# Two-part scatters of the slope diagonals, sent ahead of the moved rows

## The chip, the cores and the metric

The kernel runs on the 8 cores of one Trainium2 chip. Every core works on its own one of 8 sequences with its own copy of the weights, and the cores exchange nothing. The metric is the device time of an execution in microseconds, which is that of its slowest core. Engines: PE is TensorE, DVE VectorE, ACT ScalarE, POOL GpSimd, SP the SyncE queue that issues nearly all DMA transfers.

## What is computed

Each core computes one transformer block on x [1024, 128]: an attention that samples 33 positions around each token, and a mixture of experts. Cut to what matters:

```python
h = layernorm(x)                                   # [1024, 128], 8 heads of 16
wp = silu(h @ w_wave + b_wave).reshape(l, 3, H)
freq  = mean_h(sigmoid(wp[:, 0]) * 15 + 1)
phase = mean_h(tanh(wp[:, 1]) * 16)
decay = mean_h(sigmoid(wp[:, 2]) * 9.5 + 0.5)
sample_pos = centers + stride_grid * freq + phase  # stride_grid -16..16
idx, valid = clip(int(sample_pos), 0, l - 1), 0 <= sample_pos < l
values = h[idx]
qk = einsum(silu(h @ w_query + b_query), key_weight)            # one number per token and head
attn = softmax(qk * |stride| * freq / 4, masked) * exp(-|stride| * freq / decay)
out = sum_s(values * attn / sum(attn))
x = x + silu((out * se_gate(out)) @ w_out)
h2 = layernorm(x)                                  # shared expert + top 2 of 8 experts, hidden 512
x = x + shared(h2) + sum_e(gate_e * expert_e(h2))
```

## The kernel before

The sampling is turned into dense work. The 1024 tokens are cut into 16 windows of 64 queries (`NJ`, index j), two to a tile t of 128 tokens. A window needs 3 to 5 chunks of 128 source rows; a chunk of a window is a slot, and there are 72 (`SLOTS`; windows 0 to 3 begin at slots 0, 3, 7 and 11). Per slot:

- `exponent(n)` (L844): TensorE multiplies the window's `features` (128 partitions by source row) by its `diagonal` (128 by 512) in two matmuls. The features say how far a source row is from a query, once cut off at the top (VectorE, `top_features`, L1222) and once at the bottom (ScalarE, `bottom_features`, L638). Each fills 64 of the 128 partitions. The diagonal carries each query's slopes per head; only its diagonal blocks of 8 numbers are not zero.
- `exps(n)` (L628): ScalarE takes the exponential out of PSUM.
- `product(n)` (L864): 16 small matmuls per slot with the source rows, from `xn`, or from `moved`, copies of `xn` shifted by 8 or 72 rows (first needed in window 5).
- When both windows of a tile are done, VectorE `gather`s the tile into `mix` (L1281, L1282). After four tiles and the softmax denominators it scales the half (L1292), and TensorE starts on the gate of that half (L883).

TensorE issues exponents in groups of four and the four products of the group before behind them, so the first gather, after product 6, comes behind exponents 8 to 11. VectorE prepares the features of later windows, the sums of the softmax and weight remainders in an order fixed in `attention_plan`. Weights of the experts come in the first 20 us; the experts follow the attention.

The diagonals go through DRAM. At the start SP clears four areas of `diag_dram` with zeros (L401, L405; semaphores `cleared`, `cleared_odd`). `slopes` on VectorE writes `parts` for half of the tiles, high and low part (a) of the slopes up and down (f), and its last instruction is L1118 (`parts_ready`). `spread(t)` scatters tile t's slopes to the diagonal blocks in DRAM: four transfers (L380), one for each window b and f, of 64 x 2 pieces of 8 numbers. `load_diagonal(j)` (L428) reads a whole area, 512 KB, into one of `ND` = 3 buffers. An area serves every second tile, a buffer every third window; only the blocks are overwritten.

Since each f is scattered to its own half of the rows, `(b ^ f)`, the top features stand on partitions 0 to 63 for even windows and 64 to 127 for odd ones, and the bottom features on the other half.

SP's order is that of its code: after the loads of weights `move_rows` (four copies, L419 and L420, waiting for the normalised rows `xn_ready`), then the scatter of tile 0, loads 0 and 1, the scatter of tile 1, load 2, weights 8 and 9, and then by turns. SP issues in order: a wait holds all behind it.

Of the kernel before, what the change touches and what calls it, by code (L numbers as in the profile page):

```python
# [8 lines left out]
def build_program(nc, x, w_proj, vectors, w_se1, b_se1, w_se2, b_se2, w_out, w1, w2, gate_w, gates_dram, diag_dram, out):  # L9

    F32, F32R, BF16 = mybir.dt.float32, mybir.dt.float32r, mybir.dt.bfloat16
    U32, I16, U16 = mybir.dt.uint32, mybir.dt.int16, mybir.dt.uint16
    ALU = mybir.AluOpType
    ACT = mybir.ActivationFunctionType
# [3 lines left out]
    P = 128  # L18
# [10 lines left out]
    NH = NW // 3  # L29
# [8 lines left out]
    HB = P // 2  # L38
    NJ = L // HB
    SHIFTS = (0, (-LOW) % P, (HB - LOW) % P)  # L40

    def window(j):

        first, end = j * HB - LOW, j * HB + HIGH
        if first < 0:
            return 0, 0, 0, -(-end // P)
        if end > L:
            c = first // P
            return 0, c, c * P, NT - c
        copy = 1 if first % P == SHIFTS[1] else 2  # L50
        return copy, first // P, first, -(-(end - first) // P)
# [8 lines left out]
    NX, NF, ND, NRAW, NHID = 5, 4, 3, 8, 4  # L60
# [32 lines left out]
    with ctx:  # L93
# [60 lines left out]
        parts = sb("parts", [P, NT, 2, 2, NH], F32R)  # L154
# [28 lines left out]
        away = halves[:, 7:9].bitcast(BF16)  # L183
# [9 lines left out]
        features = operands[:, 0:NF * WMAX].rearrange("p (k w) -> p k w", k=NF)  # L193
        diagonal = operands[:, NF * WMAX:NF * WMAX + ND * 2 * NH * HB].rearrange("p (k n) -> p k n", k=ND)
# [65 lines left out]
        s = {n: sem(n) for n in names}  # L260
        x_loaded = (s["x_loaded_0"], s["x_loaded_1"])
        gates_loaded = (s["gates_loaded_0"], s["gates_loaded_1"])
        parts_out = (s["parts_out_even"], s["parts_out_odd"])
# [109 lines left out]
        def spread(eng, t):  # L373

            for b in range(2):
                for f in range(2):
                    row = (2 * (t % 2) + b) * P + (b ^ f) * HB
                    to = bass.AP(tensor=diag_dram.tensor, offset=row * 2 * NH * HB,
                                 ap=[[2 * NH * HB + NH, HB], [NH * HB, 2], [1, NH]])
                    eng.dma_start(to, parts[b * HB:(b + 1) * HB, t, :, f, :].bitcast(F32)  # L380
                                  ).then_inc(parts_out[t % 2], 16)

        with nc.Block(no_gpsimd_drain=True) as block:

            @block.sync
            def _(sp):

                sp.dma_start(x_in[:, 0:NTH], x_dram[:, 0:NTH, :]).then_inc(x_loaded[0], 16)
                sp.dma_start(proj_w[:], w_proj).then_inc(s["proj_loaded"], 16)

                def load_weights(n):
                    g = USE[n]
                    src = w1[:, g, :] if g <= NE else w2[:, g - NE - 1, :]
                    if NRAW <= n < NSTAGED:

                        weights_low_done(sp, n - NRAW)
                    sp.dma_start(raw[n], src).then_inc(raw_loaded[n], 16)

                sp.wait_ge(s["zeroed"], 1)
                for r in range(2):  # L400
                    sp.dma_start(diag_dram[r], diagonal[:, 0].bitcast(F32)).then_inc(s["cleared"], 16)  # L401
                for n in range(FIRST_RAWS):
                    load_weights(n)
                for r in range(2, 4):
                    sp.dma_start(diag_dram[r], diagonal[:, ND - 1].bitcast(F32)).then_inc(s["cleared_odd"], 16)  # L405
                small = [(se1_w[:], w_se1), (se2_w[:], w_se2), (out_w[:], w_out), (gate_wT[:], gate_w),
                         (se1_b[:, 0:1], b_se1.rearrange("(p a) -> p a", a=1)),
                         (se2_b[:, 0:1], b_se2.rearrange("(p a) -> p a", a=1))]
                for dst, src in small:
                    sp.dma_start(dst, src).then_inc(s["small_loaded"], 16)  # L410
                for n in range(FIRST_RAWS, NRAW):
                    load_weights(n)

                def move_rows():

                    sp.wait_ge(s["xn_ready"], 2)
                    for a in range(2):
                        r = SHIFTS[a + 1]
                        sp.dma_start(moved[0:P - r, a], xn[r:P, 0:NT - 1]).then_inc(s["rows_moved"], 16)  # L419
                        sp.dma_start(moved[P - r:P, a], xn[0:r, 1:NT]).then_inc(s["rows_moved"], 16)  # L420

                def load_diagonal(j):

                    t = j // 2
                    sp.wait_ge(parts_out[t % 2], 64 * (t // 2 + 1))
                    if j >= ND:
                        sp.wait_ge(s["exponents"], SLOTS_BEFORE[j - ND + 1])
                    sp.dma_start(diagonal[:, j % ND].bitcast(F32), diag_dram[2 * (t % 2) + j % 2]  # L428
                                 ).then_inc(diag_loaded[j % ND], 16)

                move_rows()
                sp.wait_ge(s["cleared"], 32)
                sp.wait_ge(s["parts_ready"], 1)
                spread(sp, 0)
                load_diagonal(0)
                load_diagonal(1)
                sp.wait_ge(s["cleared_odd"], 32)
                spread(sp, 1)
                for j in range(2, NJ):
                    if j % 2 and (j + 1) // 2 < NT:  # L440
                        t = (j + 1) // 2
                        if t == NTH:
                            sp.wait_ge(s["parts_ready"], 2)
                        for used in (2 * t - 4, 2 * t - 3):
                            sp.wait_ge(diag_loaded[used % ND], 16 * (used // ND + 1))
                        spread(sp, t)
                    load_diagonal(j)
                    if j == 2:
                        for n in range(NRAW, NSTAGED):
                            load_weights(n)  # L450


                sp.wait_ge(s["wide_ready"], 2)
                for n in range(NSTAGED, NSTAGED + OF_SUMS):
                    load_weights(n)
                for hf in range(2):
                    sp.wait_ge(s["gatesT_ready"], hf + 1)
                    sp.dma_start(gates_dram[hf], gatesT[:, hf]).then_inc(s["gates_stored"], 16)
                    sp.wait_ge(s["gates_stored"], 16 * (hf + 1))
                    for e in range(NE):  # L460
                        m = hf * NE + e + 1
                        if m > 2:

                            sp.wait_ge(s["down_read"], m - 1)
                        sp.dma_start(gate_wide[:, m % 2], gates_dram[hf, e].partition_broadcast(P)
                                     ).then_inc(gates_loaded[m % 2], 16)
                        if m == 2:

                            sp.wait_ge(s["mixed_slot"], NS)
                            for n in range(NSTAGED + OF_SUMS, NG):  # L470
                                load_weights(n)


                sp.wait_ge(s["summed"], NE)
                sp.dma_start(out[:, 0:HALF], acc[:, 0:HALF]).then_inc(s["stored"], 16)
                for i, part in enumerate(LAST_PARTS):
                    sp.wait_ge(s["summed_last"], i + 1)
                    sp.dma_start(out[:, part], acc[:, part]).then_inc(s["stored"], 16)
                sp.wait_ge(s["stored"], 16 * (1 + len(LAST_PARTS)))
# [89 lines left out]
            def _(act):  # L569
# [60 lines left out]

                def bottom_features(j):

                    w, own, other = (slice(0, window(j)[3] * P), slice(j % 2 * HB, (j % 2 + 1) * HB),
                                     slice((1 - j % 2) * HB, (2 - j % 2) * HB))
                    act.wait_ge(s["away_ready"], j // 2 + 1)
                    if j >= NF:
                        act.wait_ge(s["exponents"], SLOTS_BEFORE[j - NF + 1])
                    nc.scalar.activation(features[other, j % NF, w], away[own, j // 2 % 2, w], ACT.Identity,  # L638
                                         bias=less_kmin[own, j // 2:j // 2 + 1]).then_inc(s["bottom_ready"], 1)

                def envelopes():
# [344 lines left out]
            def _(dve):  # L986
# [228 lines left out]
                def top_features(j):  # L1215

                    w, own = slice(0, window(j)[3] * P), slice(j % 2 * HB, (j % 2 + 1) * HB)
                    dve.wait_ge(s["away_ready"], j // 2 + 1)
                    if j >= NF:

                        dve.wait_ge(s["exponents"], SLOTS_BEFORE[j - NF + 1])
                    V.tensor_scalar(features[own, j % NF, w], away[own, j // 2 % 2, w], kmax[own, j // 2:j // 2 + 1], 0.0,  # L1222
                                    ALU.subtract, ALU.min).then_inc(s["top_ready"], 1)

                ROUND = (0, "stride", "kept", "place", "size", 1, "half steps", "missed", "apart", "away")
# [256 lines left out]
```

## Time and profile before

| | us |
|---|---|
| time, median of 3 runs (221.89 to 223.76) | 222.58 |
| profiled execution, its time | 224.65 |
| its slowest core (1), span | 223.0 |
| its other cores, spans | 217.5 to 219.6 |
| PE busy on core 1 | 203.5 (91%) |
| DVE busy | 160.5 (72%) |
| ACT busy | 157.5 (71%) |
| POOL busy | 57.1 (26%) |
| DMA, mean | 99 GB/s |

The span runs from the first to the last instruction of a core; the execution's time is that of the slowest core and what lies around its span. The rows further down come from the same execution. Start times are counted from the span's start, an idle time in brackets stands behind the row in front of which it lies, with what ended it. `operands` is the buffer that holds features and diagonals at this stage. DMA issues of SP appear as SPq with the time SP was taken up by the issue, not that of the transfer. On PE the numbers behind x count 128 x 512 matmuls: two per slot at L844.

### The profile page before, as it was taken

The numbers are of one execution on the slowest core, as the hardware profiler recorded it, in microseconds if no ns is written. First come the engines' busy times: TensorE is split into PE (matmuls) and PEld (weight loads), VectorE is DVE, ScalarE is ACT, GpSimd is POOL, SyncE is SP. The second block draws the span as 40 slices with busy tenths as digits, with TensorE's granted clock in tenths as the row PEclk, the third lists the DMA queues.
The fourth block names the chain that finished last, engine by engine and source line by source line (L and its number), as shares of the span: only waits on it lengthen the run. The fifth ranks groups of instructions, "written<-read, shape, count | busy, mean of one in ns | idle before, by whom it ended". The sixth has DMA issues, their size and how long they took to land.

```text
span 223.0 us, 4879 instructions; the slowest of 8 cores (217.5 to 223.0 us)
## 1 busy us (share of the span) xinstructions
PE 203.5 (91%) x1317; PEld 148.4 (67%) x1317; DVE 160.5 (72%) x405; ACT 157.5 (71%) x291; POOL 57.1 (26%) x53
## 2 busy tenths in 40 slices
PE   6997955769999899979899999999999999999993
PEld 2964423547777546657568668888887888888882
DVE  6635787848878874796559679999888556666662
ACT  2357384976999476978397777779578777777760
POOL 4306020210202100200023455477222303333332
PEclk9999796988999999999999999999999999999999
DMA  4999515665445323220347011011110311111301
GB/s 141 256 262 215 157 31 182 193 190 148 142 111 186 95 99 95 97 91 9 64 157 255 0 49 49 16 36 47 47 50 3 96 47 51 47 47 47 96 3 47
DMA packets 15053, 22.03 MB, mean 99 GB/s; under 512 B 6146, under 2 KB 7715, under 8 KB 15027
## 3 DMA queue, kind: packets, MB, share of 16 engines
q1 hardware_dynamic: 14497, 21.45, 33.6%
q10 hardware_dynamic: 530, 0.26, 0.4%
q8 instruction: 12, 0.20, 0.4%
q14 instruction: 14, 0.11, 0.2%
HBM read 18.01 MB, written 2.79 MB: 93 GB/s over the span
## 4 chain that ended last, share of the span: by engine, by line
PE 74%; SPq 6%; DMA 5%; DVE 5%; issue 5%; ACT 3%; DVEq 0%; POOL 0%; ACTq 0%; POOLq 0%
PE bank L844 10%; PE bank L931 8%; PE bank L947 8%; PE bank L953 8%; PE bank L952 8%; PE bank L932 7%; PE bank L933 7%; PE bank L864 6%; DMA diagonals<-parts 3%; SPq L380 3%; DMA operands<-diagonals 2%; PE bank L763 2%; PE bank L769 2%; PE bank L794 1%; PE bank L887 1%
## 5 line engine op out<-in xcount | busy, mean ns | idle before, releaser
L1363 DVE TENSOR_TENSOR operands<-weightT,operands 128x512 fp32r<-128x512 f32 x72 | 57.6, 810 | 24.7 <-ACT operands L708 23.2
L704 ACT ACTIVATE weightT<-bank 128x512 f32<-128x512 f32 x72 | 43.5, 604 | 19.1 <-PE bank L933 18.4
L844 PE MATMUL bank<-operands 128*128 128x512 f32 x144 | 41.5, 424 | 8.2 <-DMA operands<-diagonals 6.7
L708 ACT ACTIVATE operands<-bank 128x512 fp32r<-128x512 f32 x72 | 43.2, 600 | 0.0
L551 POOL TENSOR_TENSOR acc<-acc,work 128x512 f32<-128x512 f32 x15 | 27.2, 1814 | 54.8 <-DVE work L1386 54.6
L844 PEld LDWEIGHTS bank<-operands 128*128 128x128 f32 x144 | 26.4, 197 | 20.4 <-issue 16.0
L931 PE MATMUL bank<-xT_hi,w_hi 128*128 128x512 f32 x72 | 29.3, 407 | 0.5 <-ACT operands L708 0.5
L952 PE MATMUL bank<-operands,w_hi 128*128 128x512 f32 x72 | 28.7, 398 | 0.0
L947 PE MATMUL bank<-operands,w_hi 128*128 128x512 f32 x72 | 28.6, 397 | 0.0
L932 PE MATMUL bank<-xT_lo,w_hi 128*128 128x512 f32 x72 | 28.5, 397 | 0.0
L933 PE MATMUL bank<-xT_hi,w_lo 128*128 128x512 f32 x72 | 28.5, 396 | 0.0
L953 PE MATMUL bank<-operands,w_lo 128*128 128x512 f32 x72 | 28.5, 396 | 0.0
L628 ACT ACTIVATE weightT<-bank 128x512 f32<-128x512 f32 x42 | 23.2, 593 | 4.7 <-PE bank L844 4.2
L538 POOL TENSOR_SCALAR work<-columns,token 128x640 int16<-128x640 int16 (+1 forms) x6 | 7.1, 1182 | 48.8 <-DVE work L1189 48.8
L931 PEld LDWEIGHTS bank<-xT_hi,w_hi 128*128 128x128 f32 x72 | 13.6, 188 | 5.7 <-issue 2.8
L947 PEld LDWEIGHTS bank<-operands,w_hi 128*128 128x128 f32 x72 | 13.5, 188 | 3.5 <-issue 0.3
L933 PEld LDWEIGHTS bank<-xT_hi,w_lo 128*128 128x128 f32 x72 | 13.6, 188 | 3.3
L952 PEld LDWEIGHTS bank<-operands,w_hi 128*128 128x128 f32 x72 | 13.6, 189 | 3.2
L953 PEld LDWEIGHTS bank<-operands,w_lo 128*128 128x128 f32 x72 | 13.6, 189 | 3.2
L932 PEld LDWEIGHTS bank<-xT_lo,w_hi 128*128 128x128 f32 x72 | 13.6, 188 | 2.9
L628 ACT ACTIVATE acc<-bank 128x512 f32<-128x512 f32 x20 | 11.2, 596 | 4.3 <-PE bank L844 3.5
L515 POOL TENSOR_TENSOR w_lo<-sums,w_hi 128x512 fp32r<-128x512 f32 x4 | 5.8, 1461 | 28.1 <-DVE w_hi L1392 28.1
(223 smaller groups left out, 300.4 us busy)
## 6 DMA issues: line engine op xcount, KB each, us to landing
operands<-diagonals SPq DMA_DIRECT2D x16, 512.0 KB, 3.9
work<-gates_by_expert SPq DMA_DIRECT2D x16, 256.0 KB, 3.2
stage<-in_w SPq DMA_DIRECT2D x10, 256.0 KB, 8.5
diagonals<-operands SPq DMA_DIRECT2D x4, 512.0 KB, 9.1
sums<-in_w SPq DMA_DIRECT2D x4, 256.0 KB, 5.0
moved<-in_w SPq DMA_DIRECT2D x3, 256.0 KB, 4.5
diagonals<-parts SPq DMA_DIRECT2D x32, 4.0 KB, 2.5
moved<-xn SPq DMA_DIRECT2D x1, 420.0 KB
```

The lines of the kernel that those rows point to most:

```text
L551: G.tensor_tensor(acc[:, half], acc[:, half], scaled[:, m % 2], ALU.add).then_inc(s["summed"], 1)
L628: nc.scalar.activation(weight_slots[n % len(weight_slots)], turn[n % NX][:], ACT.Exp).then_inc(s["weights_ready"], 1)
L704: nc.scalar.activation(hid[:, n % NHID], ups[n % len(ups)][:], ACT.Silu)
L708: nc.scalar.activation(hid_hi[:, m % 2, k], ups[n % len(ups)][:], ACT.Silu).then_inc(s["hidden_hi"], 1)
L844: ins = nc.tensor.matmul(turn[n % NX][:], features[:, j % NF, cols], diagonal[:, j % ND, a * NH * HB:(a + 1) * NH * HB], start=a == 0, sto ...
L931: nc.tensor.matmul(ps, w_hi[:, e, units], xT_hi[:, half], start=True, stop=False)
L932: nc.tensor.matmul(ps, w_hi[:, e, units], xT_lo[:, half], start=False, stop=False)
L933: nc.tensor.matmul(ps, w_lo[:, e, units], xT_hi[:, half], start=False, stop=True).then_inc(s["up_done"], 1)
L947: nc.tensor.matmul(ps, w_hi[:, g, units], hi, start=k == 0, stop=False)
L952: nc.tensor.matmul(ps, w_hi[:, g, units], lo, start=False, stop=False)
L953: nc.tensor.matmul(ps, w_lo[:, g, units], hi, start=False, stop=k == NHC - 1).then_inc(s["down_done"], 1)
L1363: V.tensor_tensor(hid_lo[:, m % 2, k], hid[:, n % NHID], hid_hi[:, m % 2, k].bitcast(F32), ALU.subtract).then_inc(s["hidden_lo"], 1)
```

## The change

Three things change together.

1. The layout in DRAM. A window's area is now [2 (a), 128 rows, 512] instead of [128 rows, 2, 512], and f = 0 goes to rows 0 to 63 in every window. So one transfer can scatter both f of a window: `spread` issues two transfers of 64 x 4 pieces in place of four of 64 x 2. `load_diagonal` reads each partition's 4 KB as two pieces of 2 KB.
2. The features follow: top features on partitions 0 to 63, bottom features on 64 to 127, in all windows. For odd windows VectorE thus reads partitions 64 to 127 and writes 0 to 63; before, it wrote where it read. ScalarE crosses in the even windows only; before, it crossed in all.
3. SP's order: the scatters of tiles 0 and 1, then loads 0, 1 and 2, then the moved rows; the first wait takes in `cleared_odd`.

```diff
--- before.py
+++ after.py
         def spread(eng, t):
 
             for b in range(2):
-                for f in range(2):
-                    row = (2 * (t % 2) + b) * P + (b ^ f) * HB
-                    to = bass.AP(tensor=diag_dram.tensor, offset=row * 2 * NH * HB,
-                                 ap=[[2 * NH * HB + NH, HB], [NH * HB, 2], [1, NH]])
-                    eng.dma_start(to, parts[b * HB:(b + 1) * HB, t, :, f, :].bitcast(F32)
-                                  ).then_inc(parts_out[t % 2], 16)
+                to = bass.AP(tensor=diag_dram.tensor, offset=(2 * (t % 2) + b) * 2 * P * NH * HB,
+                             ap=[[NH * HB + NH, HB], [HB * NH * HB, 4], [1, NH]])
+                eng.dma_start(to, parts[b * HB:(b + 1) * HB, t].rearrange("p a f h -> p (a f) h").bitcast(F32)
+                              ).then_inc(parts_out[t % 2], 16)
...
-                    sp.wait_ge(parts_out[t % 2], 64 * (t // 2 + 1))
+                    sp.wait_ge(parts_out[t % 2], 32 * (t // 2 + 1))
                     if j >= ND:
                         sp.wait_ge(s["exponents"], SLOTS_BEFORE[j - ND + 1])
-                    sp.dma_start(diagonal[:, j % ND].bitcast(F32), diag_dram[2 * (t % 2) + j % 2]
+                    src = bass.AP(tensor=diag_dram.tensor, offset=(2 * (t % 2) + j % 2) * 2 * P * NH * HB,
+                                  ap=[[NH * HB, P], [P * NH * HB, 2], [1, NH * HB]])
+                    sp.dma_start(diagonal[:, j % ND].rearrange("p (a n) -> p a n", a=2).bitcast(F32), src
                                  ).then_inc(diag_loaded[j % ND], 16)
 
-                move_rows()
                 sp.wait_ge(s["cleared"], 32)
+                sp.wait_ge(s["cleared_odd"], 32)
                 sp.wait_ge(s["parts_ready"], 1)
                 spread(sp, 0)
-                load_diagonal(0)
-                load_diagonal(1)
-                sp.wait_ge(s["cleared_odd"], 32)
                 spread(sp, 1)
-                for j in range(2, NJ):
+                for j in range(3):
+                    load_diagonal(j)
+                move_rows()
+                for j in range(3, NJ):
...
-                    if j == 2:
+                    if j == 3:
                         for n in range(NRAW, NSTAGED):
                             load_weights(n)
...
-                    nc.scalar.activation(features[other, j % NF, w], away[own, j // 2 % 2, w], ACT.Identity,
+                    nc.scalar.activation(features[HB:P, j % NF, w], away[own, j // 2 % 2, w], ACT.Identity,
...
-                    V.tensor_scalar(features[own, j % NF, w], away[own, j // 2 % 2, w], kmax[own, j // 2:j // 2 + 1], 0.0,
+                    V.tensor_scalar(features[0:HB, j % NF, w], away[own, j // 2 % 2, w], kmax[own, j // 2:j // 2 + 1], 0.0,
                                     ALU.subtract, ALU.min).then_inc(s["top_ready"], 1)
```

On SP, the queue that issues the transfers, the stretch from the moved rows (`moved`) to the third scatter (`diagonals<-parts`), before; `operands<-diagonals` are the loads, `stage` the weights 8 and 9:

```order
L419 DMA moved<-xn 8x896 [waits xn_ready]
L420 DMA moved<-xn 120x896
L419 DMA moved<-xn 72x896
L420 DMA moved<-xn 56x896
L380 DMA diagonals<-parts 64x2x8 [waits cleared,parts_ready]
L380 DMA diagonals<-parts 64x2x8 x3
L428 DMA operands<-diagonals 128x1024 [waits parts_out_even] x2
L380 DMA diagonals<-parts 64x2x8 [waits cleared_odd]
L380 DMA diagonals<-parts 64x2x8 x3
L428 DMA operands<-diagonals 128x1024 [waits parts_out_odd]
L397 DMA stage<-in_w 128x512 [waits weights_lo_first] x2
```

The same stretch of SP in the changed kernel, down to the weights:

```order
L378 DMA diagonals<-parts 64x4x8 [waits cleared,cleared_odd,parts_ready]
L378 DMA diagonals<-parts 64x4x8 x3
L428 DMA operands<-diagonals 128x2x512 [waits parts_out_even] x2
L428 DMA operands<-diagonals 128x2x512 [waits parts_out_odd]
L417 DMA moved<-xn 8x896 [waits xn_ready]
L418 DMA moved<-xn 120x896
L417 DMA moved<-xn 72x896
L418 DMA moved<-xn 56x896
L378 DMA diagonals<-parts 64x4x8 [waits diag_loaded_0,diag_loaded_1]
L378 DMA diagonals<-parts 64x4x8
L428 DMA operands<-diagonals 128x2x512 [waits parts_out_odd,exponents]
L395 DMA stage<-in_w 128x512 [waits weights_lo_first] x2
```

The four moved rows went from in front of the first scatter to behind load 2; scatter 1 moved ahead of loads 0 and 1; the scatter of tile 2 now stands ahead of load 3 and of the weights. On the other engines each instruction keeps its place.

## Rows read from the trace of the kernel before

**Rows 1.** Chain of waits, core 1, 18 to 60 us: start, length (us), what

```profile
24.47 1.00 SPq L420
...
28.24 2.55 DMA diagonals<-parts
...
34.29 4.80 DMA diagonals<-parts
...
43.35 4.63 DMA operands<-diagonals
```

**Rows 2.** Timeline of VectorE, core 1: start, length, work [idle before it, released by]

```profile
23.53 0.18 DVE L1118 TENSOR_TENSOR parts<-slope_down,parts 128x32 fp32r<-128x32 f32 x1
...
50.54 0.35 DVE L1281 TENSOR_SCALAR mix<-bank,parity 128x128 f32<-128x128 f32 x1 [3.15 <-PE bank L864]
...
57.80 0.35 DVE L1281 TENSOR_SCALAR mix<-bank,parity 128x128 f32<-128x128 f32 x1 [0.75 <-PE bank L864]
...
66.65 0.35 DVE L1281 TENSOR_SCALAR mix<-bank,parity 128x128 f32<-128x128 f32 x1 [0.54 <-PE bank L864]
...
77.24 0.69 DVE L1292 TENSOR_TENSOR mix<-mix,bank 128x512 f32<-128x512 f32 x1
```

**Rows 3.** Timeline of TensorE, core 1: its first exponents and two waits

```profile
35.63 4.15 PE L844 MATMUL bank<-operands 128*128 128x512 f32 x10 [3.45 <-DMA operands<-diagonals]
...
42.82 0.70 PE L844 MATMUL bank<-operands 128*128 128x512 f32 x2 [1.21 <-DMA operands<-diagonals]
...
48.22 0.74 PE L844 MATMUL bank<-operands 128*128 128x512 f32 x2 [2.07 <-DMA operands<-diagonals]
```

**Rows 4.** Timelines of core 7: VectorE's two rows, TensorE at slot 11

```profile
24.67 0.18 DVE L1118 TENSOR_TENSOR parts<-slope_down,parts 128x32 fp32r<-128x32 f32 x1
...
73.84 0.69 DVE L1292 TENSOR_TENSOR mix<-mix,bank 128x512 f32<-128x512 f32 x1
...
45.90 0.70 PE L844 MATMUL bank<-operands 128*128 128x512 f32 x2 [0.68 <-DMA operands<-diagonals]
```

**Rows 5.** Timelines of VectorE: core 2 (two rows), then core 3 (two rows)

```profile
21.91 0.18 DVE L1118 TENSOR_TENSOR parts<-slope_down,parts 128x32 fp32r<-128x32 f32 x1
...
71.71 0.69 DVE L1292 TENSOR_TENSOR mix<-mix,bank 128x512 f32<-128x512 f32 x1
...
22.05 0.18 DVE L1118 TENSOR_TENSOR parts<-slope_down,parts 128x32 fp32r<-128x32 f32 x1
...
73.05 0.69 DVE L1292 TENSOR_TENSOR mix<-mix,bank 128x512 f32<-128x512 f32 x1
```

**Rows 6.** Spans and granted clocks of four cores

```profile
core 1: 223.0 us, clock 0.977
core 2: 217.5 us, clock 0.969
core 3: 218.8 us, clock 0.966
...
core 7: 219.6 us, clock 0.991
```

**Rows 7.** `diagonals`: issues (ns) and landing (us); then landing of loads into `operands`

```profile
L380 SPq DMA_DIRECT2D diagonals<-parts x32: 578/592/1282, 25.6 to 82.7; - x32
...
L405 SPq DMA_DIRECT2D diagonals<-operands x2: 429/430/430, 8.0 to 8.4; - x2
...
DMA to landing us min/median/max: 1.8/3.4/11.9
...
DMA to landing us min/median/max: 3.4/4.4/7.1
```

**Rows 8.** Timeline of ScalarE, core 1: bottom features of windows 0 and 1

```profile
32.90 1.36 ACT L638 ACTIVATE operands<-work,less_kmin 64x384 fp32r<-64x384 bf16 x2
```

**Rows 9.** Groups by form, core 1, 20 to 80 us: busy us, mean ns

```profile
L1222 DVE TENSOR_SCALAR operands<-work,token 64x640 fp32r<-64x640 bf16 x9 | 4.9, 548 | 0.3 <-PE bank L844 0.2
...
L638 ACT ACTIVATE operands<-work,less_kmin 64x640 fp32r<-64x640 bf16 x8 | 6.6, 829 | 0.2
```

More of the change, by code:

```diff
@@ L631, in bottom_features @@
                 def bottom_features(j):
-                    w, own, other = (slice(0, window(j)[3] * P), slice(j % 2 * HB, (j % 2 + 1) * HB),
-                                     slice((1 - j % 2) * HB, (2 - j % 2) * HB))
+                    w, own = slice(0, window(j)[3] * P), slice(j % 2 * HB, (j % 2 + 1) * HB)
                     act.wait_ge(s["away_ready"], j // 2 + 1)
```

## The prediction, before the changed kernel was run

> **What bounds the kernel now.** I read four views: the spans of the cores, the chain that ended last on the slowest core, TensorE's timeline at its waits, and VectorE's timeline between two of its instructions. Times are those of the profiled execution: its slowest core spans 223.0 us and the execution took 224.65 us, so 1.65 us lie outside the span. The median of the three runs is 222.58 us, 2.07 us less than the profiled one.
>
> On core 1 the chain of waits [rows 1] shows what the change aims at. VectorE has the first slopes (`parts`) ready at 23.53 + 0.18 = 23.71 [rows 2], but SP is issuing the last of the four copies of moved rows until 24.47 + 1.00 = 25.47, and only then starts on the scatter. The last of four scatters lands 2.55 us after its issue, then the loads go out. The scatter of tile 1 is issued behind loads 0 and 1 and takes 4.80 us to land, the load of window 3 takes 4.63 us. TensorE waits three times for a loaded diagonal: 3.45, 1.21 and 2.07 us, 6.73 in all, with its first exponent at 35.63 and slot 11 (the first of window 3) at 48.22 [rows 3].
>
> It is not 6.7 us of span, though. VectorE's row L1118 (parts ready) and its row L1292 (first half of `mix` ready, for which TensorE waits) frame the stretch. From L1118 to L1292 core 1 takes 77.24 - 23.53 = 53.71 us [rows 2], core 7 takes 73.84 - 24.67 = 49.17 [rows 4], core 2 49.80 and core 3 51.00 [rows 5]. What follows L1292 is the same everywhere: 223.0 - 77.24 = 145.76 on core 1, 219.6 - 73.84 = 145.76 on core 7, 145.79 and 145.75 on cores 2 and 3 [rows 2, 4, 5, 6]. On core 1 VectorE waits for TensorE at three gathers in that stretch, 3.15 + 0.75 + 0.54 = 4.44 us [rows 2], and 53.71 - 4.44 = 49.27 is core 7's number again. So 49.17 us is VectorE's own work from the slopes to `mix`. A core's span is: its time of L1118 + 49.17 + its VectorE waits + 145.76. TensorE's waits count only as far as they make VectorE wait: 4.54 on core 1, 1.83 on core 3, 0.63 on core 2, nothing on core 7, although core 7's TensorE also waited 0.68 for a diagonal [rows 4].
>
> **The change part by part.** *Order on SP.* Before L1118 nothing changes on any engine, so each core's L1118 stays. The new first wait also needs `cleared_odd`; those clears are issued by 8.4, and the slowest landing of any transfer of this tensor is 11.9 us [rows 7], so 20.3 at the latest: no wait. From 23.71 on: two scatters of tile 0 and two of tile 1. I bound the new form (twice the elements) by 0.59 us, the median now, and 1.28, the longest row [rows 7]; it is nearest to the old form, so I take 0.6 to 1.2. Tile 0 is then issued by 24.9 to 26.3, lands 2.55 later [rows 1], loads 0 and 1 go out at 27.5 to 28.9 instead of 30.85, and at 4.6 us they are there by 32.1 to 33.5. ScalarE's bottom features of window 0 end at 32.90 + 1.36 / 2, about 33.6 [rows 8]: this is what the first exponent waits for next, so it starts at 33.65 and not 35.63. Load 2 goes out at 28.7 to 31.4 and no longer waits behind a 4.80 us scatter, which removes the 1.21.
>
> *The moved rows* now stand in front of scatter 2 and load 3: four issues of at most 1.00 each [rows 1] end by 32.4 to 35.4, scatter 2 by 33.6 to 38.0. Load 3 also needs the exponents of window 0: 33.65 plus three slots at 0.83, the pace of the ten matmuls in 4.15 behind the first wait [rows 3], is 36.1. So it goes out at 36.1 to 38.0. With 4.63 us [rows 1] it lands at 40.7 to 42.6; with the longest landing of any load, 7.1 [rows 7], at 45.1. Products need moved rows only from window 5 on, far later.
>
> *Is that soon enough?* Core 7 is the witness: its TensorE passed slot 11 at 45.90 - 24.67 = 21.2 us after L1118 and VectorE never waited [rows 4]; on core 1 it was 48.22 - 23.53 = 24.7. With the change core 1 is at slot 11 after 33.65 - 23.53 + (48.22 - 35.63 - 1.21 - 2.07) = 19.4 us, still counting its slow stretch; load 3 lands 17.2 to 19.1 us after L1118, at the very worst 21.6. So the waits of VectorE go on every core, 4.4 to 4.5 us on core 1, 1.8 on core 3. TensorE would then run ahead, wait for ScalarE and VectorE, and might fall to 1.2 GHz behind that wait: the ten exponent matmuls behind the wait of 3.45 us took 0.415 each [rows 3]. Eight at that pace are 3.3 us, at most half of it, 1.7, more than at 2.4 GHz; against a lead of 21.2 - 19.4 = 1.8 us I book 0 to 0.3.
>
> *Half the scatters.* In steady state each tile costs SP two issues less, 1.2 us, or nothing if an issue doubles. TensorE has no wait for a diagonal after 48.22, so this is hidden either way by the lead that each load has. *Loads in pieces of half the size*: bounds 3.4 and 7.1 us to landing [rows 7]; I take the present times, hidden likewise.
>
> *Features.* VectorE's odd windows now read partitions 64 to 127 and write 0 to 63. VectorE has no such row now. Its straight form takes 548 ns for 640 elements; ScalarE crosses halves in every window now and takes 829 [rows 9]. Lower bound: no change, since the element count is the same and that already fills the time. Upper: as ScalarE, 0.28 more in each of the five odd windows up to L1292 (1, 3, 5, 7, 9), 1.4 us straight onto the bound. I take 0, by the row of the same engine.
> The Trainium skill, "Vector Engine (DVE) Microarchitecture Reference", section 3.8, has an instruction of 33 to 64 partitions write to either half of the partitions by its output routing, which would add nothing: by that rule the sum stays at 221.3, by ScalarE's row it would be 222.7. No run here shows it yet.
>
> *Sum.* Profiled execution: core 1 becomes 23.53 + 49.17 + 145.76 = 218.5, but core 7 stays at 219.6 and is now the slowest: 219.6 + 1.65 = 221.25, so 3.4 us less of the 4.5. In the median run, 222.58, the slowest core spans 220.93. A core as late as core 7 with the mean wait of cores 2 and 3, 1.23 us, gives 24.67 + 49.17 + 1.23 + 145.76 + 1.65 = 222.48, which is that run. Without the wait: 221.25, I say 221.3, 0.6% below the median.
>
> **The rivals.**
> 1. *The latest core has nothing to lose.* The wait is largest where the scatter met other transfers, the lateness comes from before L1118. If the slowest core is usually one like core 7, the time stays near 222.5. For it: core 7 exactly [rows 4]. Against: 222.58 is 1.3 above what core 7 alone gives.
> 2. *The waits decide.* If most runs are slow by a core like core 1 and the latest start is nearer its 23.53, the result is 23.53 + 49.17 + 145.76 + 1.65 = 220.1. For it: the slowest of eight here was core 1, and the three runs spread by 1.9 us. Against: one of eight cores starts at 24.67.
> 3. *Slower: the crossed features.* They lie on the engine that bounds the stretch. At ScalarE's price 222.7, within 1%. It decides from 0.7 us a window, each at over 1.2 us: 221.3 + 5 x 0.7 = 224.8. Nothing in the rows comes near that.
> 4. *Load 3 late behind the moved rows*, so that the wait is only moved: at the worst bound 21.6 - 21.2 = 0.4 us, 221.7.
> 5. *The scatters gain nothing on the first exponent* because a double scatter takes double: worst first load 28.9 + 7.1 = 36.0, half a microsecond later than now, but slot 11 is still at 21.8 and VectorE's wait shrinks to about 0.6: 221.9.
>
> **How the numbers follow.** A 1% difference, about what a measurement of this kernel can tell from none, is 220.35 on one side and 224.81 on the other. Forecast 0.48 (220.4 to 222.0); rival 1 0.17; rival 2 0.22, nearly all below 220.35; rival 3 0.06, of which 0.05 above 224.8; rivals 4 and 5 0.07 together. Faster by over 1%: 0.24; within: 0.70; slower: 0.06. The range runs from a little below rival 2 to a little above rival 1 and rival 3's ScalarE price: 219.5 to 223.0.
>
> **What would show it.** In the changed profile: the first scatter on SP directly after L1118; TensorE's first exponent about 10 us after it on core 1's pattern and released by ScalarE's features; no wait of TensorE for a diagonal at slots 7 and 11; no wait of VectorE at the first three gathers; L1118 to L1292 about 49.2 us on all cores, 145.8 behind it; the slowest core being the one with the latest L1118. Wrong would be: 49.2 grown by the odd windows' rows (over 0.55 us), a wait for load 3, or a later L1118.

## The result and the profile after

| | before | changed |
|---|---|---|
| time, median (20 runs each) | 222.50 us | 221.55 us (220.62 to 222.7) |
| ratio of the changed kernel to the one before | | 0.9964, 95% interval 0.9946 to 0.9981 |
| profiled execution | 224.65 us | 221.54 us |
| its slowest core, span | 223.0 us (core 1) | 219.9 us (core 0) |

It is 0.4% faster, within the 1% that the prediction called no change, and 0.25 us above the predicted 221.3. Run again on two chips beside other kernels it measured 0.9942 and 0.9946 (below), so about half a per cent is a fair size. Some executions run slow as a whole, with the cores of one die granted a lower clock: ratios and intervals here and below leave them out, medians don't.

The spans and granted clocks of the cores; [rows 6] had 217.5 to 223.0:

```profile
core 0: 219.9 us, clock 0.982
core 1: 218.1 us, clock 0.984
...
core 5: 218.4 us, clock 0.984
core 6: 218.6 us, clock 0.992
core 7: 217.0 us, clock 0.976
```

SyncE's timeline on core 0, the counterpart of the first pieces of the chain in [rows 1]:

```profile
24.39 2.67 SPq L378 DMA_DIRECT2D diagonals<-parts  x4
27.17 2.76 SPq L428 DMA_DIRECT2D operands<-diagonals  x3
30.02 0.81 SPq L417 DMA_DIRECT2D moved<-xn  x1
...
34.85 1.32 SPq L378 DMA_DIRECT2D diagonals<-parts  x2
36.33 0.49 SPq L428 DMA_DIRECT2D operands<-diagonals  x1
```

Four scatters take SP 2.67 us, 0.67 each, and the first load follows at once: the last landing of tile 0 is over by then. Load 3 goes out at 36.33, 12.2 us behind the slopes (24.13, below). On core 1 before, it was 43.35 [rows 1] less 23.53 [rows 2], 19.8.

VectorE's timeline on core 0, the rows that answer to [rows 2]: the parts, the four gathers of the first half, and `mix` (L1117, L1280 and L1291 are now the lines of L1118, L1281 and L1292):

```profile
24.13 0.19 DVE L1117 TENSOR_TENSOR parts<-slope_down,parts 128x32 fp32r<-128x32 f32 x1
...
47.93 0.34 DVE L1280 TENSOR_SCALAR mix<-bank,parity 128x128 f32<-128x128 f32 x1
...
54.50 0.33 DVE L1280 TENSOR_SCALAR mix<-bank,parity 128x128 f32<-128x128 f32 x1
...
62.72 0.34 DVE L1280 TENSOR_SCALAR mix<-bank,parity 128x128 f32<-128x128 f32 x1
...
72.34 0.33 DVE L1280 TENSOR_SCALAR mix<-bank,parity 128x128 f32<-128x128 f32 x1
...
73.30 0.69 DVE L1291 TENSOR_TENSOR mix<-mix,bank 128x512 f32<-128x512 f32 x1
```

No bracket is left: VectorE waits for TensorE at no gather. From the parts to `mix` core 0 takes 73.30 - 24.13 = 49.17 us, to the hundredth the 49.17 that core 7 had before [rows 4]. I call this stretch the frame. On the eight cores it is 49.15 to 49.28, where it was 49.17 to 53.71.

TensorE's timeline on core 0: the first exponents, slot 11, and the end of the frame with the gate product (L882) and what follows:

```profile
33.52 3.78 PE L843 MATMUL bank<-operands 128*128 128x512 f32 x10 [2.45 <-DMA operands<-diagonals]
...
43.90 0.70 PE L843 MATMUL bank<-operands 128*128 128x512 f32 x2 [1.31 <-DMA operands<-diagonals]
45.59 2.11 PE L843 MATMUL bank<-operands 128*128 128x512 f32 x8
...
74.14 1.02 PE L882 MATMUL bank<-mix,se_w 128*32 128x512 f32 x2 [2.09 <-DVE mix L1291]
75.09 3.49 PE L843 MATMUL bank<-operands 128*128 128x512 f32 x8
```

Two of the three waits of [rows 3] are still here, shorter, and cost nothing, since slot 11 starts 43.90 - 24.13 = 19.8 us behind the slopes. New is the last row: eight matmuls take 3.49 us behind a wait of 2.09. Windows of core 0 behind the first exponents' wait and there (busy us and count of PE, PEld, DVE, ACT and POOL, then granted clock, DMA share, GB/s):

```profile
36.00:38.00 2.00, 2.00 (x10) 1.71 (x8) 1.73 (x7) 1.95 (x4) 0.00 (x0) 0.53 0.97 239
...
70.00:72.00 2.00, 2.00 (x37) 1.32 (x35) 1.90 (x4) 1.69 (x3) 0.00 (x0) 1.00 0.47 79
72.00:74.00 2.00, 0.04 (x4) 0.00 (x0) 1.90 (x6) 0.10 (x1) 0.47 (x1) 1.00 0.50 183
...
76.00:78.00 2.00, 2.00 (x7) 1.43 (x5) 1.32 (x4) 2.00 (x5) 0.00 (x0) 0.50 0.01 5
```

TensorE is idle from 72 to 74 and is granted 0.50, the 1.2 GHz level, from 76 to 78. Behind the wait of 2.45 us at the first exponents it was near that level too (0.53 from 36 to 38), without making VectorE wait. The tail behind `mix` is 219.9 - 73.30 = 146.60 us on core 0, where [rows 6] and [rows 2, 4] gave 145.76. Cores 2 and 3 have 146.59 and 146.62, the other five 145.71 to 145.80. The wait was 2.07 to 2.10 us on cores 0, 2, 3, 6 and 7, but only three of those five lost the clock.

### The profile page after: what moved, and what is told of

Its sections match the earlier page's. It is cut to its first block, busy times and chain, and to the rows that moved or that the text cites. A ratio compares the mean times of both kernels' runs of the same rounds, so it can differ in the third digit from the quotient of the medians.

```text
span 219.9 us, 4863 instructions; the slowest of 8 cores (216.7 to 219.9 us)
## 1 busy us (share of the span) xinstructions
PE 201.6 (92%) x1317; PEld 147.4 (67%) x1317; DVE 160.8 (73%) x405; ACT 156.7 (71%) x291; POOL 57.2 (26%) x53
## 4 chain that ended last, share of the span: by engine, by line
PE 76%; DVE 11%; issue 6%; ACT 2%; DMA 2%; DVEq 1%; ACTq 0%
PE bank L843 12%; PE bank L930 8%; PE bank L946 8%; PE bank L952 8%; PE bank L951 8%; PE bank L931 7%; PE bank L932 7%; PE bank L863 7%; DMA x_in<-in_x 2%; PE bank L762 2%; PE bank L793 1%; DVE work L1196 1%; PE bank L886 1%; PE bank L882 1%; PE bank L891 1%
## 5 line engine op out<-in xcount | busy, mean ns | idle before, releaser
L637 ACT ACTIVATE operands<-work,less_kmin 64x640 fp32r<-64x640 bf16 (+2 forms) x16 | 12.4, 774 | 3.6 <-DVE work L1212 3.0
```

## The experiments

Kernels on the same chip share their runs of the kernel before. Frames are those of the profiled execution: the range over the eight cores, and the mean.

| kernel | chip | median, us | before, us | ratio, 95% interval | frames, us (mean) |
|---|---|---|---|---|---|
| e1_order_only | A | 222.73 | 223.28 | 0.9993 (0.9970 to 1.0016) | 49.15 to 51.73 (49.97) |
| e2_two_part_only | A | 223.10 | 223.28 | 0.9975 (0.9948 to 1.0001) | 49.16 to 52.13 (50.37) |
| e3_filled_wait | A | 221.96 | 223.28 | 0.9941 (0.9911 to 0.9970) | 49.14 to 49.74 (49.27) |
| e4_exponents_in_wait | A | 223.30 | 223.28 | 1.0005 (0.9968 to 1.0042) | 49.14 to 49.28 (49.19) |
| a1_changed_again | B | 220.59 | 222.07 | 0.9942 (0.9923 to 0.9962) | 49.13 to 49.33 (49.20) |
| f3_filled_again | B | 220.56 | 222.07 | 0.9941 (0.9918 to 0.9965) | 49.12 to 49.21 (49.16) |
| g1_order_only_again | C | 221.80 | 222.07 | 0.9997 (0.9971 to 1.0024) | 49.44 to 50.81 (50.21) |
| g2_two_part_again | C | 221.39 | 222.07 | 0.9984 (0.9960 to 1.0008) | 49.14 to 51.07 (49.55) |
| g3_changed_third | C | 220.67 | 222.07 | 0.9946 (0.9927 to 0.9966) | 49.15 to 49.77 (49.24) |
| g4_scatter1_behind_loads | C | 222.86 | 222.07 | 1.0035 (1.0014 to 1.0056) | 49.35 to 53.13 (51.57) |

Two more, e5 and e6, ran once each on chip B, so their times carry no interval.

### The order alone and the scatters alone

```diff
 # order only: from the kernel before
-move_rows()
 sp.wait_ge(s["cleared"], 32)
+sp.wait_ge(s["cleared_odd"], 32)
 sp.wait_ge(s["parts_ready"], 1)
 spread(sp, 0)
-load_diagonal(0)
-load_diagonal(1)
-sp.wait_ge(s["cleared_odd"], 32)
 spread(sp, 1)
-for j in range(2, NJ):
+for j in range(3):
+    load_diagonal(j)
+move_rows()
+for j in range(3, NJ):
 ...
-    if j == 2:
+    if j == 3:
         for n in range(NRAW, NSTAGED):
             load_weights(n)
```

> Only SP's order is changed: four-part scatters and features as before. My theory (VectorE's 49.2 us from L1118 to L1292 bound the stretch once TensorE is early enough): eight scatters of 0.6 us in front of the loads put load 0 out about 1.2 us later than in the changed kernel, slot 11 comes at 20 to 21 us after L1118, which is still enough: 49.2 us on all cores, no VectorE wait, time 221.3 to 221.8, ratio to the kernel before about 0.996. Rival (halving the scatters carries the gain): VectorE waits of 0.5 us and more on most cores, time about 222.3, ratio near 1.

> Only the layout is changed: scatters in two parts and features on fixed halves, moved rows ahead of the scatter and loads 0 and 1 ahead of the scatter of tile 1, as before. My theory (the order carries the gain): load 0 goes out 1.2 us earlier than before and load 2 about 2.4 us earlier, so the waits shrink but stay where they were long: VectorE waits of 0 to 2 us, time 221.8 to 222.4. Rival (halving carries it): 49.2 us on all cores, 221.5. Rival for the features: if VectorE's crossed windows cost something, L1118 to L1292 is over 49.3 us on cores without a wait.

The second kernel takes this order back out of the changed one and keeps all the rest. Both theories missed: with the order alone VectorE waited up to 2.6 us and the ratio stayed near 1, as its rival had it; with the scatters alone it waited up to 3.0 us. Neither half gave a difference that its interval can tell from none, so both were run again beside the changed kernel, on one chip:

> SP's new order with the four-part scatters and the layout of before, now beside the changed kernel on one chip. The first such run gave a ratio to the kernel before of 0.9993 and frames of 49.15 to 51.73 us. Theory (the order pays only if the scatters are few, since eight of them hold SP for 5.2 to 6.0 us ahead of the first load): ratio 0.997 to 1.000, mean frame 49.7 to 50.1, clearly behind the changed kernel. Rival (the order does it all, the first run was noise): the same ratio as the changed kernel within 0.001, mean frame 49.2 to 49.4.

> Two-part scatters, the new layout and features, with SP's order of before, beside the changed kernel on one chip. The first such run gave 0.9975 and frames of 49.16 to 52.13. Theory (the moved rows ahead of the scatters and load 2 behind scatter 1 still cost VectorE waits): ratio 0.997 to 0.999, mean frame 49.9 to 50.6. Rival (the halved scatters do it all): within 0.001 of the changed kernel, mean frame 49.2 to 49.4.

> The changed kernel itself, beside its two halves on one chip. Both theories: ratio 0.994 to 0.9965 and a frame of 49.1 to 49.4 on all cores.

The changed kernel is 0.9946 there, its halves are 0.9997 and 0.9984, both in the range of their theories. The "order does it all" rival falls. "The scatters do it all" falls less clearly: the intervals of g2 and g3 still overlap between 0.9960 and 0.9966, but the medians are 0.72 us apart. The mean frame of g2 (49.55) lies between its theory (49.9 to 50.6) and the rival (49.2 to 49.4): five of its cores have no wait left, core 7 has a frame of 51.07. Its first load goes out 5.7 to 7.2 us behind the slopes, since the moved rows are still ahead of the scatter, and load 3 at 15.0 to 17.1.

Why does the order alone not pay? SP's timeline and TensorE's first exponents of g1_order_only_again, core 4 (slopes at 21.85):

```profile
22.11 5.76 SPq L380 DMA_DIRECT2D diagonals<-parts  x8
27.98 1.80 SPq L428 DMA_DIRECT2D operands<-diagonals  x3
...
38.14 0.49 SPq L428 DMA_DIRECT2D operands<-diagonals  x1
```

```profile
33.60 4.60 PE L844 MATMUL bank<-operands 128*128 128x512 f32 x10 [4.80 <-DMA operands<-diagonals]
```

Eight transfers, the two tiles in four parts each, hold SP for 5.76 us (5.1 to 5.2 on the other cores), against 2.67 for the four of the changed kernel that carry the same bytes: 0.72 (0.64 to 0.66) and 0.67 us each. The issue is paid per transfer. The first load goes out 6.1 us behind the slopes (5.5 to 5.6 on the others) instead of 3.0. On this core the first exponent waits 4.80 us, and what is behind it runs slow too: 4.60 us for ten matmuls, against 2.53 on core 5 of the changed kernel. Load 3 leaves 16.3 us behind the slopes.

### Scatter 1 behind the loads

```diff
 # from the changed kernel
 spread(sp, 0)
-spread(sp, 1)
-for j in range(3):
-    load_diagonal(j)
+load_diagonal(0)
+load_diagonal(1)
+spread(sp, 1)
+load_diagonal(2)
 move_rows()
```

> The changed kernel with the scatter of tile 1 put back behind loads 0 and 1; the moved rows stay behind load 2. Theory (what matters is that the moved rows no longer stand ahead of the first scatter; scatter 1 has slack): two issues less ahead of the first load, so loads 0 and 1 go out about 1.3 us earlier, load 2 about 3 us later, load 3 at 14 to 15.5 us behind the slopes instead of 12.2 and landed by 20, still ahead of 21.2; frames 49.1 to 49.5, ratio within 0.001 of the changed kernel. Rival (both first scatters must be ahead): slots 7 and 11 wait over 2 us for their diagonals, VectorE waits at the gathers on two or more cores, mean frame 49.7 or more, ratio 0.002 or more above the changed kernel.

Two small transfers decide all of the gain and more: the changed kernel with them moved behind two loads is slower than the kernel before, by 0.35%, and 0.9% behind the changed one. The theory that scatter 1 has slack fell, and the rival's waits, frames and ratio came. VectorE waits for TensorE 1.4 to 4.0 us on seven cores and 0.17 on core 7. Its chain of waits on core 5 (slopes at 21.73) shows the reason:

```profile
22.74 1.91 DMA diagonals<-parts
24.71 0.39 SPq L428
25.19 0.42 SPq L428
25.66 0.59 SPq L378
26.30 5.78 DMA diagonals<-parts
32.13 0.37 SPq L428
32.60 0.80 SPq L417
...
38.47 5.83 DMA operands<-diagonals
```

A transfer of the same form lands in 1.91 us ahead of the loads and in 5.78 behind two loads of 512 KB; on the eight cores it is 1.91 to 2.04 and 4.33 to 5.83. SP stands still meanwhile, since load 2 waits for that landing, and the four moved rows, scatter 2 and load 3 are queued behind load 2. Load 3 leaves at 38.47, 16.7 us behind the slopes, and is there at 44.3, 22.6 behind them. The Trainium skill, "DMA: Bandwidth & Descriptors", section "Queues, rings and completion order", has each DMA engine consume the descriptors that SyncE's queue gives it in ring order; 1.91 against 5.78 us agrees. That the order on the queue makes the difference, and not the load on the engines at that time, is argued: the scatter was not tried on another queue.

TensorE's timeline on core 2 of this kernel (slopes at 22.06) adds a second point:

```profile
42.67 1.19 PE L844 MATMUL bank<-operands 128*128 128x512 f32 x2 [4.10 <-DMA operands<-diagonals]
45.66 3.20 PE L844 MATMUL bank<-operands 128*128 128x512 f32 x8
```

Slot 11 starts 42.67 - 22.06 = 20.6 us behind the slopes, before the 21.2 that the prediction took as soon enough, and yet VectorE waits 0.67 at its second gather:

```profile
53.16 0.35 DVE L1281 TENSOR_SCALAR mix<-bank,parity 128x128 f32<-128x128 f32 x1 [0.67 <-PE bank L864]
```

Behind its idle 4.10 us TensorE is granted 0.50, the 1.2 GHz level, from 42 to 48:

```profile
42.00:44.00 2.00, 1.33 (x6) 0.70 (x10) 1.68 (x10) 0.08 (x1) 0.00 (x0) 0.50 0.95 295
...
46.00:48.00 2.00, 2.00 (x6) 1.52 (x6) 1.89 (x5) 1.44 (x5) 0.88 (x1) 0.50 0.66 211
```

Ten matmuls take 1.19 + 3.20 us there, against 0.70 + 2.11 on core 0 of the changed kernel behind a wait of 1.31: 1.6 us more. A long wait can be paid once as a wait and again as clock.

### The moved rows further back

```diff
 for j in range(3):
     load_diagonal(j)
-move_rows()
 ...
     if j == 3:
         for n in range(NRAW, NSTAGED):
             load_weights(n)
+        move_rows()
```

> The changed kernel with the moved rows behind load 3 and weights 8 and 9 instead of in front of scatter 2. Theory (the moved rows cost nothing where they stand, since load 3 has time): TensorE's wait for load 3, 0.9 to 2.2 us on several cores of the changed kernel, gets shorter by 1 to 2 us, VectorE's 49.2 us stay, time unchanged within 0.3 us. Rival (load 3 behind the moved rows costs): the stretch gets shorter than 49.1 us. Products need the moved rows from window 5 on; if they come too late there, a wait at L863 shows it.

One execution, 221.44 us, frames 49.15 to 51.95 (mean 49.77). TensorE's wait for load 3 is gone on seven cores, as expected, but VectorE's 49.2 us did not stay, nor did they get shorter as the rival had it. On cores 4, 6 and 7 TensorE waits for load 4 instead (0.29, 1.64 and 0.59 us); core 6's timeline of TensorE, at slot 16:

```profile
51.27 2.09 PE L843 MATMUL bank<-operands 128*128 128x512 f32 x8 [1.64 <-DMA operands<-diagonals]
```

Load 4 now stands behind the four rows. Core 6 has the frame of 51.95, but not by load 4 alone: its TensorE had waited 2.75 us for load 1, which took 9.27 us to land, and 1.89 for load 3. One execution can't rank the times. It shows that a part of the wait moves on to the next load.

### Does VectorE bound the stretch?

```diff
+for n in range(EARLY, NSTAGED):
+    G.memset(w_lo[:, USE[n], :].bitcast(F32), 0.0)
 ...
-    V.tensor_tensor(w_lo[:, USE[n], :], raw[n], w_hi[:, USE[n], :].bitcast(F32),
+    V.tensor_tensor(w_lo[:, USE[n], 0:8], raw[n][:, 0:8], w_hi[:, USE[n], 0:8].bitcast(F32),
```

> The changed kernel with three weight remainders of VectorE (L1258, 0.68, 0.69 and 1.20 us in the kernel before) cut to 8 of 512 columns; the rest of them is zero, so that part of the experts' result is left out. Theory (VectorE's own work is the bound from L1117 to L1291): the stretch falls from 49.2 to about 47.0 us plus what VectorE then waits for TensorE; TensorE has 2.1 us of lead at L882 on the better cores, so 47.0 to 47.8. Rival (TensorE or ScalarE is as near: VectorE's new lead turns into waits at the gathers): 48.7 to 49.2.

This kernel leaves out 504 of 512 columns of three weight remainders, so its result is not that of the block; GpSimd fills them with zeros, which is work that the changed kernel doesn't have.

The frames fell to 48.00 to 49.32 us, mean 48.39, between theory and rival, and the one time is 219.37. So VectorE's work does set the frame, as the constant 49.17 says. But the mean fell by 0.8, not by 1.4 to 2.2. The three rows got shorter by 1.6 us only (core 6: from 0.68, 0.69 and 1.21 to 0.15, 0.16 and 0.68), and TensorE comes next: core 1's timeline of VectorE has

```profile
60.34 0.35 DVE L1282 TENSOR_SCALAR mix<-bank,parity 128x128 f32<-128x128 f32 x1 [1.07 <-PE bank L865]
```

There TensorE stands about 1.1 us behind VectorE; on five cores the wait at this gather is 0.17 to 0.23, on the other three 0.74 to 1.07.

### The clock behind the gate's wait

```diff
 # e3 and f3: ahead of the gate product, four matmuls that nobody reads
+if hf == 0:
+    for _ in range(4):
+        nc.tensor.matmul(turn[44 % NX][:], features[:, 9 % NF, 3 * P:4 * P],
+                         diagonal[:, 9 % ND, 0:NH * HB], start=True, stop=True)
```

> The changed kernel with four matmuls of 512 columns, about 1.0 us, whose result is overwritten, in front of TensorE's wait for mix (L882, 1.1 to 2.1 us long). It computes the same. In the profile of the changed kernel three of eight cores show 146.6 us behind L1291 where the others and the kernel before show 145.75, and on core 0 the granted clock is 0.50 at 76 to 78 us, behind a wait of 2.09 us. Theory (the wait of 2.1 us costs the clock): with the wait cut to 0.1 to 1.1 us no core drops there, 145.75 on all, the mean span of a core 0.3 to 0.5 us less, time about 221.0. Rival (the 0.85 us come from the transfers or from ScalarE's place): 146.6 stays on some cores, 221.5.

> The changed kernel once more, on the same chip as the filled wait, the kernel with less work on VectorE and the kernel with the moved rows later. Theory (waits of VectorE gone, tail sometimes 0.85 us longer by the clock): 49.2 us from L1118 to L1291 on all cores, behind it 0.8 to 0.9 us more on some of the cores with a wait of 2.1 us at L882 and on none with 1.1 us, ratio to the kernel before 0.994 to 0.998. Rival (the ratio of 0.9964 was that of one chip): above 0.999.

> The changed kernel with four overwritten matmuls in front of TensorE's wait for mix, again, now beside the changed kernel on one chip. Theory (the long wait costs the clock on a part of the cores): mean span of a core 0.2 to 0.5 us below the changed kernel's, no core at 1.2 GHz in the 8 us behind L1291, ratio 0.001 to 0.002 lower than the changed kernel's. Rival (no effect in the time, since the slowest core is seldom one that loses the clock there): mean span and time equal within 0.1 us.

With the wait filled no core was at the low level in the 8 us behind `mix`, in either run. Core 0's TensorE in e3_filled_wait:

```profile
70.60 1.19 PE L883 MATMUL bank<-operands 128*128 128x512 f32 x4
71.79 1.02 PE L886 MATMUL bank<-mix,se_w 128*32 128x512 f32 x2
72.74 1.65 PE L843 MATMUL bank<-operands 128*128 128x512 f32 x6
```

In a1 the wait of 2.1 us cost clock on cores 3, 4 and 5 (tails 146.67 to 146.91) and not on cores 0 and 2 (145.81, 145.70). Filling it made no difference in time: 220.56 against 220.59, ratios 0.9941 and 0.9942, as the rival had it. In a1 the slowest cores were 0 and 6, which had lost no clock. So the two equal ratios fit a cost that lies mostly on cores that are not the slowest. In the execution of the result's section the slowest core had the loss; a filled wait was not run on that chip.

```diff
 # e4: the gate product behind exponent 46 instead of ahead
+if n == 46:
+    post(0, 1)
 ...
-if n[0] == "pe":
+if n[0] == "pe" and n[1] != 1:
```

> The changed kernel with TensorE's gate product of the first half (L882) put behind exponents 44 to 46 instead of in front of exponent 44, so that the wait for mix is filled with 1.5 us of work that has to be done anyway. Theory (TensorE's lead is useless only because it waits in order): the wait falls to 0 to 0.6 us, the clock stays up, and what follows L1291 gets shorter than 145.75 by up to 1 us where TensorE is what the rest waits for: time 220 to 221. Rival (behind L1291 the chain of ScalarE and VectorE sets the pace of the first half's gate, TensorE's earlier work only becomes a later wait): 145.75 as with the filled wait, 221.0. Against both: L882 is late by what exponents 44 to 46 overrun, and every step of the chain with it, up to 0.5 us more.

All theories missed: the frames stayed (table), but the ratio is 1.0005 where e3 on the same chip has 0.9941, and the tails reached 149.44 us on core 3. The wait at `mix` shrank, but another of the same length stands behind it; TensorE's timeline on core 3:

```profile
72.89 1.02 PE L882 MATMUL bank<-mix,se_w 128*32 128x512 f32 x2 [0.46 <-DVE mix L1293]
75.94 0.70 PE L843 MATMUL bank<-operands 128*128 128x512 f32 x2 [2.02 <-ACT weightT L628]
...
80.01 3.78 PE L843 MATMUL bank<-operands 128*128 128x512 f32 x8
```

ScalarE frees a bank late, TensorE waits 2.02 us, and eight matmuls further on take 3.78. Core 3 is granted 0.50 to 0.51 from 78 to 84 us, core 6 0.50 (tail 148.07), core 4 0.52 from 76 to 78 (147.14). Core 5 has the same 2.02 us and no slow matmuls behind it, and a tail of 145.77.

On this chip cores 0 to 3 showed tails of 147.3 to 148.3 us in e1, e2 and e3 too, without a lost clock behind `mix`. Windows of e3_filled_wait, core 0 first, then core 5:

```profile
142.00:144.00 2.00, 2.00 (x9) 1.64 (x8) 1.78 (x4) 1.41 (x3) 1.63 (x2) 0.81 0.00 0
...
142.00:144.00 2.00, 2.00 (x10) 1.61 (x9) 1.82 (x4) 1.68 (x4) 1.30 (x2) 1.00 0.00 0
```

All of cores 0 to 3 are granted 0.81 from 118 to 122 and from 140 to 146 us, cores 4 to 7 are not. This is far behind the changed stretch and falls in e1 and e2 just as well; why these cores are granted less is open.

## Why the prediction came out as it did

**The sum of a core.** "VectorE's own work from the slopes to `mix`" is 49.17 us plus its waits: right, on all eight cores here (49.15 to 49.28) and in a1 (49.13 to 49.33). In g3 core 4 still waits 0.70 and has 49.77.

**The waits of VectorE go**: right on all cores but that one. What goes with them is the early load 3: 11.5 to 13.1 us behind the slopes on the eight cores (predicted 12.6 to 14.5), 15 or more in g1, g2 and g4. On core 4 of g3 the bound on landings failed, 7.1 us for the longest. Its chain of waits has load 1, and its TensorE waits for it at slot 3:

```profile
25.15 9.43 DMA operands<-diagonals
...
34.81 1.25 PE L843 MATMUL bank<-operands 128*128 128x512 f32 x4 [3.19 <-DMA operands<-diagonals]
```

Scatter 2 waits for that landing too (the order list has it), so load 3 left at 14.6 us. The prediction had counted neither a landing of 9.43 nor scatter 2's wait for it.

**Scatter issues**, bounded at 0.59 and 1.28 us: 0.67 on core 0 and 0.66 on core 5, at the low end.

**First exponent.** Predicted 10.1 us behind the slopes, released by ScalarE's features. Core 5's timeline of TensorE (slopes at 23.48):

```profile
33.94 2.53 PE L843 MATMUL bank<-operands 128*128 128x512 f32 x10 [1.58 <-ACT operands L637]
...
43.54 0.70 PE L843 MATMUL bank<-operands 128*128 128x512 f32 x2 [2.16 <-DMA operands<-diagonals]
```

10.5 us, released as said, as on five more cores (8.2 to 10.5 us). On cores 0 and 2 it was a load after all, at 9.4 and 8.8 us: there the features were ready before the load.

**"No wait of TensorE for a diagonal at slots 7 and 11": wrong.** Cores 0, 3 and 5 wait 1.31, 0.85 and 2.16 us at slot 11. TensorE reaches it earlier, and load 3 of core 5 took 7.66 us to land, over the 7.1 of [rows 7]. The chain of waits of core 5 has that load:

```profile
35.64 7.66 DMA operands<-diagonals
```

It is harmless: 20.1 us behind the slopes on core 5. The deadline of 21.2 holds for short waits only: g4 broke it at 20.6 with a wait of 4.10.

**"What follows is the same everywhere", 145.76: the term that was mis-sized.** It was 146.6 on three cores, among them the slowest. The prediction booked a clock loss of 0 to 0.3 us behind the first exponents. The clock did fall there on core 0 (ten matmuls in 3.78 us, against 2.53 on core 5), but that cost VectorE nothing. The loss that counted fell behind the wait at L882, which grew from 1.04 to 1.46 us before to as much as 2.10. That it grows because TensorE is done earlier and VectorE isn't is argued, not tried apart. It costs 0.84 us where it strikes: 24.13 + 49.17 + 145.76 + 1.65 = 220.71 would have been this execution, and it took 221.54. That the time still came out near the forecast of 221.25 is in part luck: the latest start was 24.13 instead of 24.67, which gave back 0.54 of the 0.84. Tails without a lost clock are not quite one number either: 145.68 to 146.37 in a1, f3 and g3.

**Load 2 freed from scatter 1**, priced as "removes the 1.21": right in direction, far too small. g4 shows it to be worth 0.9% in this order, because the wait holds the moved rows and load 3 too. The 4.80 us of [rows 1] and g4's 5.78 are the same pattern, a scatter issued behind two loads.

**Crossed features at no cost**: right. The groups by form of the changed kernel, core 0, 20 to 80 us, answer to [rows 9]:

```profile
L637 ACT ACTIVATE operands<-work,less_kmin 64x640 fp32r<-64x640 bf16 x9 | 7.5, 828 | 3.4 <-DVE work L1212 3.0 <-PE bank L843 0.3
L1221 DVE TENSOR_SCALAR operands<-work,token 64x640 fp32r<-64x640 bf16 x10 | 5.5, 547 | 0.5 <-DVE work L1212 0.4
```

547 ns with both kinds of window in the group, 548 before. The rule of the Trainium skill, "Vector Engine (DVE) Microarchitecture Reference", section 3.8, that an instruction of 33 to 64 partitions may write to either half, agrees with this trace.

**Loads in 2 KB pieces and the steady state**: loads land in a median of 4.3 us (page of the changed kernel; 3.9 on that of the kernel before); hidden but for the long landings above.

**The rivals.** Rival 1 (the latest core decides) fell: the time went down by 0.95 us, and by 1.4 to 1.5 on chips B and C. Rival 2 (220.1) had its condition on chips B and C, where the latest starts were 23.85 and 23.70, but not its size: the kernel before was at 222.07 there, and 220.59 and 220.67 are the ratio of the forecast (221.3 / 222.58 = 0.994), not of rival 2 (0.989). Rival 3 is excluded by the 547 ns. Rival 4 came as far as TensorE, which waited for load 3 on three cores, and made no VectorE wait; g4 is what it looks like when it does. Rival 5 is excluded by 0.67 us an issue.

## What to carry to other kernels

Send small transfers that something waits for ahead of the large ones of the same queue, and look at what stands behind that wait: an issuing queue that waits for a landing holds every later load. When you price an earlier start, ask which engine sets the frame and price only its waits; an engine that gets ahead of the frame waits at the frame's end instead, and on TensorE that wait can take the clock with it. Try an edit of two parts part by part and together: here the order alone measured 0.9993 and 0.9997, the scatters alone 0.9975 and 0.9984, neither clear of noise, and both together 0.9942 and 0.9946.

## What was not expected of the hardware

- A scatter's issue costs SP about the same whether it carries 128 or 256 pieces of 32 bytes (0.64 to 0.72 and 0.66 to 0.67 us), so halving their number halves SP's time.
- A scatter landed in 1.91 us ahead of the loads and a like one in 5.78 us behind two of 512 KB; one load of 512 KB took 9.43 us, where the median is about 4.
- A wait of TensorE of 2.07 to 2.10 us was followed by 1.2 GHz in 6 of 14 cases on the changed kernel (3 of 5 cores, 3 of 5, 0 of 4), and cost 0.85 to 1.2 us of tail; waits of 1.06 to 1.46 us at the same place in none.
